# Dispatch sums turned to model-dimension partitions, and expert products with 128 stationary columns

## The diff under test

The slot sums are made with the operands the other way round: the stationary side is a 128-column half of the normalised input, the moving side the 128 slot probabilities of a batch, so that the sums have the model dimension along the partitions. Two ScalarE copies, one for each half, regroup them by expert. The transposes and their copies are gone, and with them the ring's two "T" uses. The expert product takes, for one expert, the 32 slots of four batches as 128 stationary columns. Its result has (batch, slot) along the partitions, so the bias is loaded for all partitions and the store of a chunk is eight transfers in place of one. TensorE's order within the chunk changes as shown in `body`.

```diff
...
     ET, MT = E // P, S // P
     CHUNKS = NEXP * SLOTS // P
     PER = P // SLOTS
+    SIDES = B * SLOTS // P
+    SIDE = B // SIDES
     xfT, xf, phi_sb, row_max = res
     with Place(nc, "disp") as place:
         sb, ps, sem, sems = place.sb, place.ps, place.sem, place.sems
...
         total = sb("total", [P, P])
         inverse = [sb(f"inverse{i}", [P, P]) for i in range(2)]
         step_max = sb("step_max", [P, B])
-        slots_sb = sb("slots_sb", [P, B, E])
-        slots_T = sb("slots_T", [P, ET, B, P])
+        slots_T = sb("slots_T", [P, ET, PER, B, SLOTS])
         w_sb = sb("w_sb", [P, PER, ET, E])
-        bias = sb("bias", [P, E])
-        y_sb = sb("y_sb", [P, B, E])
+        bias = sb("bias", [P, PER, E])
+        y_sb = sb("y_sb", [P, PER, SIDES, E])
         kept = [sb(f"kept{i}", [P, B, P]) for i in range(2)]
         ring = [ps(f"ring{i}", [P, B, P]) for i in range(2)]
-        slots_ps = ps("slots_ps", [P, B, E])
+        slots_ps = ps("slots_ps", [P, ET, B, P])
         w_ready = sem("w_ready")
         ring_ready, ring_used = sems("ring_ready", 2), sems("ring_used", 2)
...
         logits_read = sem("logits_read")
         logits_stored = sems("logits_stored", 2)
         dve_step = sem("dve_step")
-        USES = ([("L", 0), ("L", 2), ("T", 0), ("L", 3), ("L", 4), ("L", 6)],
-                [("L", 1), ("T", 1), ("Y", 1), ("Y", 0), ("L", 5), ("L", 7)])
+        STORES, LOADS = PER * SIDES, 2
+        USES = ([("L", 0), ("L", 2), ("L", 3), ("L", 4), ("L", 6)],
+                [("L", 1), ("Y", 1), ("Y", 0), ("L", 5), ("L", 7)])
         def use(c, what, i):
...
                 def load_experts(c):
                     sp.dma_start(w_sb[:, :, :, :].rearrange("p x t e -> p (x t) e"),
                                  w_exp[bass.ds(c * PER, PER), :, :].rearrange("x (t p) e -> p (x t) e", p=P)).then_inc(w_ready, 16)
-                    for x in range(PER):
-                        sp.dma_start(bias[x * SLOTS:(x + 1) * SLOTS, :],
-                                     b_exp[bass.ds(c * PER + x, 1), :].to_broadcast([SLOTS, E])).then_inc(w_ready, 16)
+                    sp.dma_start(bias[:, :, :].rearrange("p x e -> p (x e)"),
+                                 b_exp[bass.ds(c * PER, PER), :].rearrange("x e -> (x e)").partition_broadcast(P)).then_inc(w_ready, 16)
                 def store(c):
                     slot, n = use(c, "Y", 0)
                     sp.wait_ge(ring_used[slot], ONE + n + 1)
-                    sp.dma_start(y_out[:, bass.ds(c, 1), :, :].rearrange("b o p e -> p (b o) e"), y_sb[:, :, :]).then_inc(y_stored, 16)
+                    for x in range(PER):
+                        for i in range(SIDES):
+                            sp.dma_start(y_out[i * SIDE:(i + 1) * SIDE, bass.ds(c, 1), x * SLOTS:(x + 1) * SLOTS, :]
+                                         .rearrange("b o s e -> b (o s) e"), y_sb[:, x, i, :]).then_inc(y_stored, 16)
                 def store_logits(c, t):
                     slot, n = use(c, "L", t)
...
                         store_logits(c, t)
                 chunk_loop(sp, body, lambda: store(CHUNKS - 1))
-                sp.wait_ge(y_stored, ONE + 16 * CHUNKS)
+                sp.wait_ge(y_stored, ONE + 16 * STORES * CHUNKS)
                 for i in range(2):
                     sp.wait_ge(logits_stored[i], ONE + 16 * CHUNKS * MT // 2)
...
                     dve.reciprocal(inverse[t % 2][:, :], total[:, :]).then_inc(inverse_ready, 1)
                 def add_bias(c, j):
-                    dve.wait_ge(w_ready, ONE + 16 * (1 + PER) * (c + 1))
-                    dve.wait_ge(y_stored, ONE + 16 * c)
+                    dve.wait_ge(w_ready, ONE + 16 * LOADS * (c + 1))
+                    dve.wait_ge(y_stored, ONE + 16 * STORES * c)
                     slot, n = use(c, "Y", j)
                     dve.wait_ge(ring_ready[slot], ONE + n + 1)
-                    out = y_sb[:, j * B // 2:(j + 1) * B // 2, :]
-                    dve.tensor_tensor(out, ring[slot][:, :, :].rearrange("p b n -> p (b n)").rearrange("p (b e) -> p b e", e=E),
-                                      bias[:, :].unsqueeze(1).to_broadcast([P, B // 2, E]), ALU.add).then_inc(ring_used[slot], 1)
+                    two = slice(j * PER // 2, (j + 1) * PER // 2)
+                    sums = ring[slot][:, :, :].rearrange("p b n -> p (b n)").rearrange("p (x i e) -> p x i e", i=SIDES, e=E)
+                    dve.tensor_tensor(y_sb[:, two, :, :], sums, bias[:, two, :].unsqueeze(2).to_broadcast([P, PER // 2, SIDES, E]),
+                                      ALU.add).then_inc(ring_used[slot], 1)
                 def body(c, before):
                     step = Steps(dve, dve_step, 1 + c * PER_CHUNK, PER_CHUNK)
...
             def _(act):
                 def slots_away(c):
                     act.wait_ge(slots_ready, ONE + MT * c + MT)
-                    act.activation(slots_sb[:, :, :], slots_ps[:, :, :], ACT.Copy).then_inc(slots_out, 1)
-                def turned(c):
-                    for j in (1, 0):
-                        slot, n = use(c, "T", j)
-                        act.wait_ge(ring_ready[slot], ONE + n + 1)
-                        act.activation(slots_T[:, :, j * B // 2:(j + 1) * B // 2, :].rearrange("p t b n -> p t (b n)"),
-                                       ring[slot][:, :, :].rearrange("p (t b) n -> p t (b n)", t=ET), ACT.Copy).then_inc(ring_used[slot], 1)
+                    for e in range(ET):
+                        ins = act.activation(slots_T[:, e, :, :, :], slots_ps[:, e, :, :].rearrange("p b (x s) -> p x b s", s=SLOTS), ACT.Copy)
+                    ins.then_inc(slots_out, 1)
                 def keep(c, t):
                     slot, _ = use(c, "L", t)
...
                         keep(c, t)
                         if before and t == 1:
                             slots_away(c - 1)
-                        if before and t == 2:
-                            turned(c - 1)
                 def last():
                     slots_away(CHUNKS - 1)
-                    turned(CHUNKS - 1)
                 chunk_loop(act, body, last)
             @block.gpsimd
...
                     if t == 0:
                         pe.wait_ge(slots_out, ONE + c)
-                    for b in range(B):
-                        ins = pe.matmul(slots_ps[:, b, :], probs[t % NPROB][:, b, :], xf[:, b * MT + t, :],
-                                        start=(t == 0 and b % 2 == 0), stop=(t == MT - 1), skip_group_check=True)
+                    for e in range(ET):
+                        for b in range(B):
+                            ins = pe.matmul(slots_ps[:, e, b, :], xf[:, b * MT + t, e * P:(e + 1) * P], probs[t % NPROB][:, b, :],
+                                            start=(t == 0 and b * P % HALF == 0), stop=(t == MT - 1), skip_group_check=True)
                     ins.then_inc(slots_ready, 1)
-                def turn_slots(c):
+                def experts(c, j):
+                    pe.wait_ge(w_ready, ONE + 16 * LOADS * (c + 1))
                     pe.wait_ge(slots_out, ONE + c + 1)
-                    for j in (1, 0):
-                        slot, n = use(c, "T", j)
-                        pe.wait_ge(ring_used[slot], ONE + n)
-                        for e in range(ET):
-                            for b in range(B // 2):
-                                ins = pe.transpose(ring[slot][:, e * B // 2 + b, :], slots_sb[:, j * B // 2 + b, e * P:(e + 1) * P], ident[:, :])
-                        ins.then_inc(ring_ready[slot], 1)
-                def experts(c, j):
-                    pe.wait_ge(w_ready, ONE + 16 * (1 + PER) * (c + 1))
-                    slot, n = use(c, "T", j)
-                    pe.wait_ge(ring_used[slot], ONE + n + 1)
                     slot, n = use(c, "Y", j)
                     pe.wait_ge(ring_used[slot], ONE + n)
-                    y_ps = ring[slot][:, :, :].rearrange("p b n -> p (b n)").rearrange("p (b e) -> p b e", e=E)
-                    for b in range(B // 2):
-                        for e in range(ET):
-                            for x in range(PER):
-                                ins = pe.matmul(y_ps[x * SLOTS:(x + 1) * SLOTS, b, :],
-                                                slots_T[:, e, j * B // 2 + b, x * SLOTS:(x + 1) * SLOTS], w_sb[:, x, e, :],
-                                                start=(e == 0 and b % 2 == 0), stop=(e == ET - 1), skip_group_check=True)
+                    sums = ring[slot][:, :, :].rearrange("p b n -> p (b n)").rearrange("p (x i e) -> p x i e", i=SIDES, e=E)
+                    for k in range(PER // 2):
+                        x = j * PER // 2 + k
+                        for i in range(SIDES):
+                            for e in range(ET):
+                                ins = pe.matmul(sums[:, k, i, :],
+                                                slots_T[:, e, x, i * SIDE:(i + 1) * SIDE, :].rearrange("p b s -> p (b s)"), w_sb[:, x, e, :],
```

(8 more changed lines are left out.)

## The program it belongs to

```python
# b=8 batches, m=1024 rows, d=256; n=64 experts, p=32 slots; W is (64, 256, 256)
logits = jnp.einsum('bmd,dnp->bmnp', x, phi)
dispatch = jax.nn.softmax(logits, axis=0)            # over the 8 batches
slots = jnp.einsum('bmd,bmnp->bnpd', x, dispatch)
y = jnp.einsum('bnpd,nde->bnpe', slots, W) + b[None, :, None, :]
combine = softmax(logits.reshape(b, m, n * p), axis=-1)
out = jnp.einsum('bnpd,bmnp->bmd', y, combine)
```

## Where the time went without the edit

| what | value |
|---|---|
| median of 3 runs | 3067.93 us (3065.85 to 3072.39) |
| profiled execution, its own time | 3061.59 us |
| its span in the trace | 3059.8 us |
| TensorE matmul (PE), share of the span | 2811.3 us, 92% |
| VectorE (DVE), share of the span | 2189.3 us, 72% |
| ScalarE (ACT), share of the span | 1506.6 us, 49% |
| GpSimd (POOL), share of the span | 747.3 us, 24% |
| mean granted TensorE clock | 0.965 |

### One profiled run, no edit

How to read it: one execution, slowest core, us unless ns; L and a number is a source line. 1 busy time by engine, 2 the same in 40 slices (tenths; PEclk the granted TensorE clock), 3 DMA queues, 4 the chain that set the end, 5 groups by cost and what they waited for, 6 DMA issues and landing times. The chain is left out here.

```text
span 3059.8 us, 54442 instructions
## 1 busy us (share of the span) xinstructions
PE 2811.3 (92%) x20800; PEld 1996.5 (65%) x20800; DVE 2189.3 (72%) x3071; ACT 1506.6 (49%) x2548; POOL 747.3 (24%) x849
## 2 busy tenths in 40 slices
PE   8969999999999999576999999999999996999998
PEld 4633333333333333255888888888888875999998
DVE  8967777777777775276788888878888863555554
ACT  4532777777777777354223322322222323665564
POOL 4530121212121212264222222222222220111111
PEclk9986999999999999788999999999999998999999
DMA  6775454545454541473334444433344335565653
GB/s 211 265 231 75 87 90 86 91 87 91 86 91 86 92 85 37 132 251 118 78 91 98 113 96 92 91 91 84 91 116 102 91 84 200 200 218 196 214 200 111
DMA packets 350176, 378.63 MB, mean 124 GB/s; under 512 B 19380, under 2 KB 302392, under 8 KB 339512
## 3 DMA queue, kind: packets, MB, share of 16 engines
q1 hardware_dynamic: 350008, 376.38, 48.8%
HBM read 215.62 MB, written 159.91 MB: 123 GB/s over the span
## 5 line engine op out<-in xcount | busy, mean ns | idle before, releaser
L653 DVE TENSOR_REDUCE att_mx<-att_row_ps 128x1 f32<-128x1024 f32 (+7 forms) x768 | 709.9, 954 | 240.9 <-PE att_row_ps L729 228.8
L615 ACT ACTIVATE att_probs<-att_col_ps 128x512 f32<-128x512 f32 (+3 forms) x1536 | 674.1, 492 | 320.1 <-PE att_col_ps L751 307.8
L1267 PE MATMUL disp_ring<-moe_phi,moe_xfT 128*128 (+1 forms) x4096 | 485.0, 277 | 26.1 <-ACT disp_kept L1230 23.5
L1267 PEld LDWEIGHTS disp_ring<-moe_phi,moe_xfT 128*128 128x128 f32 x4096 | 478.4, 193 | 45.1 <-ACT disp_kept L1230 31.1
L726 PE MATMUL att_row_ps<-att_k,att_q 96*128 96x512 bf16 (+3 forms) x1536 | 455.1, 340 | 54.5 <-DMA att_k<-parts 25.5
L1235 ACT ACTIVATE disp_probs<-disp_probs 128x1024 f32<-128x1024 f32 x128 | 135.3, 1057 | 740.0 <-DVE disp_probs L1167 740.0
L1254 POOL TENSOR_TENSOR disp_probs<-disp_probs,disp_inverse 128x1024 f32<-128x1024 f32 x128 | 301.3, 2354 | 790.5 <-DVE disp_inverse L1183 790.5
L1279 PE MATMUL disp_slots_ps<-moe_xf,disp_probs 128*128 128x256 f32 x2048 | 465.0, 380 | 5.6 <-POOL disp_probs L1254 5.6
L751 PE MATMUL att_col_ps<-att_q,att_k 99*128 99x512 bf16 (+3 forms) x1536 | 450.8, 332 | 18.4 <-ACT att_probs L615 18.3
L1279 PEld LDWEIGHTS disp_slots_ps<-moe_xf,disp_probs 128*128 128x128 f32 x2048 | 380.6, 191 | 53.3 <-POOL disp_probs L1254 6.6
L751 PEld LDWEIGHTS att_col_ps<-att_q,att_k 99*128 99x128 bf16 x1536 | 141.8, 97 | 333.2 <-issue 223.4
(11 more groups left out here) (118 smaller groups left out, 3670.6 us busy)
## 6 DMA issues: line engine op xcount, KB each, us to landing
logits<-disp_kept SPq DMA_DIRECT2D x128, 512.0 KB, 5.3
comb_rows<-logits SPq DMA_DIRECT2D x64, 1024.0 KB, 5.1
parts<-qkv_parts SPq DMA_DIRECT2D x64, 384.0 KB, 2.8
att_q<-parts SPq DMA_DIRECT2D x192, 128.0 KB, 5.2
att_k<-parts SPq DMA_DIRECT2D x192, 128.0 KB, 7.6
v_ones<-qkv_v_ones SPq DMA_DIRECT2D x16, 1024.0 KB, 5.5
att_v<-v_ones SPq DMA_DIRECT2D x32, 512.0 KB, 9.9
att_T<-att_o_sb SPq DMA_DIRECT2D x32, 512.0 KB, 3.1
```

Of the source, the lines that this page charges most:

```text
L615: ins = act.activation(probs[i][:, h, 0:width], col_ps[slot][:, 0:width], ACT.Exp, scale=float(HD) ** -0.5)
L653: ins = dve.tensor_reduce(dst, src, AX.X, ALU.max)
L1267: ins = pe.matmul(ring[slot][:, b, :], xfT[:, e, b * S + t * P:b * S + (t + 1) * P], phi_sb[:, e, bass.ds(c * P, P)], start=(e == 0), stop ...
```

## A guess before measuring

TensorE was taken to bound dispatch: 2.5 + 1.2 + 0.3 - 0.9 - 0.2 = 2.9 us a chunk, 43 over fifteen, plus 3 in the last tail, minus 0.9 in the first chunk: 45, so 3023 us; stated 3022, 3010 to 3036 (8 in 10).

## On the chip

Change in run time: -1.6%.

The kernel after takes 3019.03 us, the median of 4 runs (3011.04 to 3021.23); the kernel before, with one more run beside it, 3066.89 us. The ratio is 0.9835, with a 95% interval of 0.9815 to 0.9855: 48 us faster by the medians. The profiled execution took 3018.85 us, its span is 3017.1 us, 42.7 less than before.

The account below looks back on a forecast made before the run.

Parts of the forecast that it names:

- TensorE bounds the stage: In dispatch TensorE sets the pace, busy 65.31 of 67 us; VectorE, busy 54.26 us, stays under the new period of about 64.6.
- The transposes give 2.5 us a chunk: TensorE's transposes in each dispatch chunk go, 2.49 us with their wait included.
- The wait ahead of the fifth logits tile goes, because slot sums now stand in between: TensorE's 1.17 us wait for a ring buffer in each chunk goes, as a group of slot sums comes before that tile.
- The new slot sums cost as much as logits, 3.57 us a tile: Having the logits' instruction form, slot sums take 3.57 us a tile in place of 3.46; eight tiles lose 0.9 us a chunk.
- the wide expert product gives 0.3: Each of a chunk's two expert halves takes 3.46 us in place of about 3.6, a gain of 0.3 us.
- a new wait on ScalarE's copy: Experts directly after the third logits tile may wait for ScalarE's copy; 0.2 us a chunk allowed for signals and first weight load.
- the first chunk loses 0.9: The first dispatch chunk has no experts and loses 0.9 us.
- the last tail's gain: At the end of dispatch, the last tail without transposes and their two copies gives about 3 us more.
- The granted clock: TensorE's granted clock in dispatch, given as 1.00 in the profile before the change.

## Looking back

### Why the prediction was right, and where its steps missed

The time came out as forecast: 3019.03 us measured, 3022 predicted (3023 by the terms as they were added up) with a range of 3010 to 3036. The main cause of the 48 us is that TensorE, which set the pace of the dispatch stage, has 3.44 us less to do or wait for in each of fifteen chunks: 67.52 us a chunk before, 64.08 after, 51.6 us in all. The end of the stage and the first chunk gave 3.4 and 1.3 us more, and the handover to the next stage took 9.0 back.

- **TensorE bounds the stage.** It was busy 65.31 of 67 us before, and 64.08 of 64.08 us after. VectorE's 54.65 us in a chunk stay off the path. This step held.
- **The transposes give 2.5 us a chunk.** In the kernel before, they took 2.49 us of TensorE's time in each chunk, 0.5 of it waiting for a ring buffer; after, there is nothing in their place. This is read from the two traces; no run took the transposes out and left all else.
- **The wait ahead of the fifth logits tile goes, because slot sums now stand in between.** It was 1.17 us, and with it went about 0.15 that the forecast left out: the groups on its two sides took 3.66 us (not 3.59) and 3.67 us (not 3.57). With the new kernel put back to the old order of groups, and nothing else, the wait returned at 1.31 us for the same releaser (ScalarE's copy of logits out of the ring), the chunk took 65.65 us, and the kernel 3046.57 us. So in the new kernel the order alone is worth about 27 us, and the reason given was the right one.
- **The new slot sums cost as much as logits, 3.57 us a tile.** Measured: 3.57 us in place of 3.46; only one tile of eight, the one ahead of the narrow expert products, had taken 3.55 before. The loss is 0.8 us a chunk, forecast at 0.9. The size held.
- **The step that missed, by 0.2 to 0.4 us a chunk: the wide expert product gives 0.3.** The groups themselves shrank as forecast: two of 3.46 us in place of 3.59 and 3.66 are 0.34. But the groups beside the narrow products had been longer too: the logits tile between the two old expert groups took 3.77 us, where the prediction counted 3.57, and the slot sums ahead of the first took 3.55 in place of 3.46. With the new kernel put back to narrow products and the single store, the groups on either side of them took 3.67 and 3.68 us, the chunk 0.66 us more, and the kernel 3022.06 us. The old form was already fast: 64 instructions with 32 columns went through in 3.6 us, 56 ns each, where one with 128 columns took 216 ns, 3.9 times as long. So the width of the stationary side brought little: with the kernel before changed in this part alone, eight stores included, the time was 3074.04 us, 0.2% slower.
- **The step that missed, by 0.2 us a chunk: a new wait on ScalarE's copy.** It never came: the copies end at 1578.69 us, and the expert group starts at 1579.13, 3.57 us after the logits tile ahead of it, with no idle time. With what the two steps above left out this makes the chunk's gain 3.44 us, not 2.9, which is 8 us more in fifteen chunks. The 0.2 us allowed for it was of the right size for a wait that does come: ahead of the fifth logits tile before, TensorE's first weight load began 0.05 us after the end of ScalarE's copy (1600.88 us), and from the first matmul to the second 0.21 us went by, where the later ones follow at 0.11.
- **The step that missed, by 2.2 us: the first chunk loses 0.9.** It gained 1.3 (65.16 us before, 63.82 after). With the old order in the new kernel it took 65.99, which is the forecast loss; the new order, which this chunk has too, gave 2.2.
- **The step that missed, by 9 us: the handover to combine.** The prediction counted the last tail's gain (3 forecast, 3.4 measured) and said nothing of the store that follows it. Combine can't start until the last chunk's results have landed, and TensorE's idle time there grew from 15.55 to 24.53 us. The eight new stores moved their 1 MB at 87 GB/s with the DMA engines' mean share at 0.27, where the single store had 346 GB/s and a share of 1.02. With the same eight stores cut so that each has 32 outermost entries in place of 4, the rate was 227 GB/s and the idle time 18.11 us.
- **The granted clock held.** It is 1.00 over the chunk, with weight loads busy 63.25 of 64.08 us, and 1.00 from 1500 to 2400 us both before and after, with weight loads busy 780.42 of 900 us before and 888.44 after.

The gains that were undersized (8 us in the loop, 2 in the first chunk) and the cost that was overlooked (9 us) met, and that they nearly cancel is luck: the predicted time is closer than the steps behind it. What stays open is why the profiled execution of the kernel before reached the dispatch stage 4.4 us earlier than that of the kernel after, through stages that the change doesn't touch. It took 3061.59 us, 5 us less than the median, and the five kernels of the experiments reached the stage as late as the kernel after, so it is likely one execution's difference; no second trace of the kernel before was taken.

### What to carry to other kernels

In a stage where one engine is always busy, add up its groups start to start over one period, with the waits between them, and with what each group costs its neighbours; look at which group fills the time that a hand-over needs, since in the new kernel the order alone was worth 1.57 us a chunk. Narrow products whose outputs fill all four groups of 32 partitions took only 4% longer here than wide ones (3.59 us in place of 3.46), so widening them brought little more than what it saved beside them: 0.66 us a chunk in the new kernel, 0.26 of it in the products themselves. And when a change cuts up a store or gives it another shape, look at the place where somebody waits for it, often the end of the stage, and at the shape of the transfer, not only at its size and row length: eight stores of the same size and rows moved at 87 GB/s here when cut one way and at 227 when cut another.

### What the runs showed of the hardware

Eight stores of 128 KB each, in rows of 1 KB, moved together at 87 GB/s when the outermost dimension of each had 4 entries, and at 227 GB/s when it had 32. The 1 MB store with 128 partitions outermost had 346. The shares of the DMA engines were 0.27, 0.95 and 1.02. Between the slow stores and the single one the number of packets under way differs, 4 or 5 against 16, and not the time of one, 49 against 48 ns. The stores with 32 entries had 15 under way, but at 63 ns each, which is why they stay below the single store; why their packets took longer is open. The two ways of cutting also differ in the partitions that a store reads, 128 against 32, and in the pieces that it writes, so the runs don't pin the rate to the number of entries alone.

SyncE's issues lengthened at the end of a row of slow stores: of the eight, the first six took 0.54 to 0.69 us and the last two about 1.5. With the same stores issued in two groups of four, 2.8 us apart, every issue took 0.54 to 0.59 us, and with the faster cut all eight were issued within 3.76 us.
